# Attention step: the row maxima turned by one matmul, the values' later parts joined, the sums turned sooner

## The chip, the core and the metric

One Trainium2 chip, one of its cores. The metric is the time of one execution on the device in microseconds (us), lower is better. The core has five engines that run side by side, each with its own list of instructions in a fixed order: TensorE (matmuls; PE in the rows), VectorE (DVE), ScalarE (ACT), GpSimd (POOL) and SyncE (SP), which issues most DMAs. They hold each other up through semaphores.

## The reference

Four layers run one after the other over a tensor of 4 sequences of 512 tokens, 128 wide. Each layer normalises `x`, computes a sequence mixer `s` and a gated expert network `g`, and adds `s * g` to `x`. The layers' mixers are a retention, a causal attention, a recurrent gate (minGRU) and another causal attention. The change touches the two attentions alone, which share one code. In short, for one layer:

```
q, k, v = split_heads(xn @ W)          # 16 heads of 8 channels, 512 tokens
scores  = q @ k.T / sqrt(8), causal
p       = softmax(scores)              # over the keys
s       = concat_heads(p @ v) @ W_out
g       = silu(experts(xn))
x       = x + s * g
```

## The kernel before

The kernel is written by hand: each engine's order of work is the order of the code, and every wait is a semaphore. `attend_tensor`, `attend_vector`, `attend_scalar`, `attend_gpsimd` and `attend_sync` are the attention's five parts, and `run` is 0 for the first attention and 1 for the second.

The work is cut into 16 groups of 4 heads of one sequence (`GROUPS`). A group passes through four stages, and a step `t` of the loop has one stage of each of four groups in it: A of group `t`, M of group `t-1`, B of group `t-2`, O of group `t-3`. So there are 19 steps, of which those from 3 to 15 have all four; steps 16 to 18 have no A. Steps 3 to 14 run in a loop of four steps a turn.

Stage A makes the scores with the queries in the rows, to find each row's maximum. TensorE fills banks of PSUM in 11 fills (`FILLS`: fill 0 is the first 128 queries of 4 heads, fills 1 and 2 two heads each of the next 128, fills 3 to 10 one head each). VectorE reduces each fill to negated maxima (line 1475) into `neg_max`. I call that reduction n. The fills take three banks in turn (`FILL_BANKS`), so a fill waits until the reduction of the bank's last user is done: fill 0 for reduction 9 of the step before, fill 1 for reduction 10.

Stage M splits the maxima in three bf16 parts on POOL (lines 1234 to 1242), once all 11 reductions are done. TensorE turns them into rows by matmuls with an identity (`stage_m`, line 1353), one for each 128 queries, into bank 3. ScalarE copies them to `max_rows` (line 1551) and SyncE moves these by a DMA into rows of the stack of queries (line 1201), so that the next scores come with the maximum taken off.

Stage B makes the scores again with the keys in the rows, in 10 units (`UNITS`: x 0 to 3, y 4 to 7, c 8 and 9), and ScalarE takes the exponential of each (line 1564) into `prob`; I call these unit n and exponential n. The units take three banks in turn too. Then `prob` is multiplied by the values (`values`, line 1360), with a column of ones that makes the sums of the softmax, into bank 7. That is done in parts: the first (`values_first`) for the x units, the second (`values_second`) for the y units, and the last (`values_last`) for the c units. The first part stands behind block 6, the second at the end of the step, the last behind block 1 of the next step.

Stage O copies bank 7 to `o_T` on ScalarE (line 1571, "the sums"), which stands between exponentials 2 and 3. TensorE turns it into bank 3 (`stage_o`, line 1390, "the turn"), after ScalarE has read the maxima out of that bank. VectorE takes the reciprocal (line 1487) and multiplies (line 1490).

TensorE's order in a step is that of the loop at its end. A block n is fill n and unit n, whose matmuls alternate (`both`; lines 1311, 1330 and 1333 are a unit's, 1283, 1288 and 1291 a fill's). VectorE's order is reductions 0 to 7, the sums of stage O, reductions 8 to 10:

```
                    if n == 1 and st.has["O"]:
                        values_last(st)
                    if n == 4 and st.has["M"]:
                        stage_m(st)
                    if n == 6 and st.has["B"]:
                        values_first(st)
                    if n == 7 and st.has["O"]:
                        stage_o(st)
                if st.has["B"]:
                    values_second(st)
```

ScalarE's order is exponentials 0 to 2, the sums, exponentials 3 and 4, the maxima (`rows`), exponentials 5 to 9.

Of the kernel before, what the change touches and what calls it, by code (L numbers as in the profile page):

```python
# [12 lines left out]
P = 128  # L13
D = 128
BATCH, SEQ = 4, 512
T = BATCH * SEQ
TILES = T // P
BT = SEQ // P
# [3 lines left out]
BF16 = mybir.dt.bfloat16  # L22
I32 = mybir.dt.int32
U32 = mybir.dt.uint32
ALU = mybir.AluOpType
ACT = mybir.ActivationFunctionType
# [103 lines left out]
def build(nc, a, out, scratch):  # L130
    ctx = ExitStack()
    with ctx:
# [6 lines left out]
        banks = ctx.enter_context(nc.psum_tensor("banks", [P, 8, 512], F32))  # L139
# [878 lines left out]
        at = Region(0, LATE)  # L1018
# [6 lines left out]
        out_bias = at("out_bias", [P, P])  # L1025
        v_all = at("v_all", [P, TILES, D])
        v_now = at("v_now", [P, 4, BT, 4, D1 + 1])
        neg_max = at("neg_max", [P, 2, BT, 4])

        max_rest = at("max_rest", [P, BT, 4])  # L1030
        max_parts = at("max_parts", [P, BT, 3, 4], BF16)
        max_rows = at("max_rows", [3 * 4, SEQ], BF16)
        o_T = at("o_T", [P, SEQ])
        o_rec = at("o_rec", [P, BT, 4])
        oT = at("oT", [P, 2, SEQ])
# [8 lines left out]
        identb = masks[:, 0:P]  # L1044
# [28 lines left out]
        at_own = sem("at_own")  # L1073
        at_reciprocal = sem("at_reciprocal")
        at_max_split = sem("at_max_split")
        at_max_turned = sem("at_max_turned")
        at_max_rows = sem("at_max_rows")
# [144 lines left out]
        def attend_gpsimd(pool, run, fetches):  # L1222
            OWN = 4

            for t in range(GROUPS + 3):
                st = Step(t, None, run)
                if st.has["M"]:
                    made = OWN * (t - 1)

                    pool.wait_ge(at_max, st.count(NF * t, NF))  # L1230
                    if t > 1 or run:
                        pool.wait_ge(at_max_turned, st.count(t - 1, 1))
                    rest = neg_max[:, (t - 1) % 2, :, :]
                    pool.tensor_copy(max_parts[:, :, 0, :], rest).then_inc(at_own, 1)  # L1234
                    pool.wait_ge(at_own, st.count(made + 1, OWN))
                    pool.tensor_tensor(max_rest, rest, max_parts[:, :, 0, :], ALU.subtract).then_inc(at_own, 1)
                    pool.wait_ge(at_own, st.count(made + 2, OWN))
                    pool.tensor_copy(max_parts[:, :, 1, :], max_rest).then_inc(at_own, 1)
                    pool.wait_ge(at_own, st.count(made + 3, OWN))
                    pool.tensor_tensor(max_rest, max_rest, max_parts[:, :, 1, :], ALU.subtract).then_inc(at_own, 1)  # L1240
                    pool.wait_ge(at_own, st.count(made + 4, OWN))
                    pool.tensor_copy(max_parts[:, :, 2, :], max_rest).then_inc(at_max_split, 1)
                if 3 <= t < GROUPS - 1:
                    pool.wait_ge(at_values, st.count(t - 2, 1))
                    values_of(pool, (t - 3) // 4 + 1, (t - 3) % 4)
                for _ in range(3 if 1 <= t < GROUPS else 0):
                    next(fetches, None)
# [19 lines left out]
        def attend_tensor(pe, run, steps):  # L1267
# [79 lines left out]
            def stage_m(st):  # L1347

                if st.t > 3 or run:
                    pe.wait_ge(at_o_read, st.count(st.t - 3, 1) if st.t > 3 else GROUPS)  # L1350
                pe.wait_ge(at_max_split, st.count(st.t, 1))
                for qt in range(BT):
                    ins = pe.matmul(banks[0:3 * 4, 3, qt * P:(qt + 1) * P], max_parts[:, qt, :, :].rearrange("p n h -> p (n h)"),
                                    identb, start=True, stop=True)
                ins.then_inc(at_max_turned, 1)

            def values(slot, parts, done):
                for kt, col in parts:
# [12 lines left out]
                    pe.wait_ge(at_oT_copied, st.count(st.t - 2, 1))  # L1371
                values((st.t - 2) % 4, ((0, 0),), at_values_x)

            def values_second(st):
                pe.wait_ge(at_exp, st.count(NU * (st.t - 2) + 8, NU))
                values((st.t - 2) % 4, ((1, 512), (3, 896)), at_values_y)

            def values_last(st):

                pe.wait_ge(at_exp, st.count(NU * (st.t - 2), NU))  # L1380
                values((st.t - 3) % 4, ((2, 1024),), at_values)

            def stage_o(st):
# [9 lines left out]
            for st in steps:  # L1393
                for n in range(NF):
                    both(st, n)
                    if n == 1 and st.has["O"]:
                        values_last(st)
                    if n == 4 and st.has["M"]:
                        stage_m(st)
                    if n == 6 and st.has["B"]:  # L1400
                        values_first(st)
                    if n == 7 and st.has["O"]:
                        stage_o(st)
                if st.has["B"]:
                    values_second(st)
                if run == 1 and st.t >= GROUPS:
                    experts3_tensor(pe, EXPERTS3_TILES[st.t - GROUPS])

# [56 lines left out]
        def attend_vector(dve, step, run, steps):  # L1465

            def stage_a(st, which):
                for n in which:
                    qt, first, heads = FILLS[n]
                    bank, length = FILL_BANKS[n], (qt + 1) * P  # L1470
                    dve.wait_ge(at_scores_a, st.count(NF * st.t + n + 1, NF))
                    if n == 0 and (st.t > 1 or run):

                        dve.wait_ge(at_max_split, st.count(st.t - 1, 1) if st.t > 1 else GROUPS)
                    dve.tensor_reduce(neg_max[:, st.t % 2, qt, first:first + heads],  # L1475
                                      banks[:, bank, 0:heads * length].rearrange("p (g l) -> p g l", g=heads),
                                      X, ALU.max, negate=True).then_inc(at_max, 1)

# [16 lines left out]

            for st in steps:
                if st.has["A"]:
                    stage_a(st, range(0, 8))
                if st.has["O"]:
                    stage_o(st)  # L1500
                if st.has["A"]:
                    stage_a(st, range(8, NF))
                if run == 0 and st.t == GROUPS:
                    gate_vector(dve, step, 1)
                if run == 0 and st.t == GROUPS + 2:
                    gate_silu_vector(dve, step, 1)
                if run == 1 and st.t == GROUPS:
                    routing_vector(dve, step, 3, read=False)
                if run == 1 and st.t >= GROUPS:
                    experts3_vector(dve, EXPERTS3_TILES[st.t - GROUPS])  # L1510
                if run == 1 and st.t == GROUPS + 2:

                    attention_bias_vector(dve, 0)
                    attention_bias_vector(dve, 1)
                    experts3_vector(dve, EXPERTS3_TILES[-1])
# [30 lines left out]
        def attend_scalar(act, run, steps):  # L1546
            def rows(st):
                if st.t > 1 or run:
                    act.wait_ge(at_max_moved, st.count(16 * (st.t - 1), 16))
                act.wait_ge(at_max_turned, st.count(st.t, 1))  # L1550
                act.activation(max_rows, banks[0:3 * 4, 3, :], ACT.Copy).then_inc(at_max_rows, 1)

            def exponential(st, n):
                kind, e = UNITS[n]
# [866 lines left out]
```

## Time and profile before

| | |
|---|---|
| median of 3 runs | 1054.42 us (1050.68 to 1055.22) |
| the profiled execution | 1054.25 us |
| its span, from the first to the last instruction | 1052.6 us |
| TensorE busy | 782.4 us, 74% of the span |
| VectorE busy | 653.0 us, 62% |
| ScalarE busy | 446.7 us, 42% |
| POOL busy | 310.3 us, 29% |
| mean granted clock of TensorE | 0.837 of full |

The two attentions are the stretches from about 400 to 545 us and from about 858 to 1012 us. Busy shares of the whole span mix stages with different limits, so the stage has to be read by itself: which wait ends last there. The starts of matmuls that overlap are modelled, so in order of time the row that counts is the one at which a wait ends.

### The profile page before, as it was taken

The page shows a single profiled execution, that of the slowest core. Times are in us where ns is not written, and L with a number is a line of the kernel's source. Part 1 is how long each engine was busy: PE and PEld are TensorE (multiplying, and loading weights), DVE is VectorE, ACT ScalarE, POOL GpSimd, SP SyncE. Part 2 cuts the span into 40 slices and gives each one's busy share as a digit, 9 for nine tenths or more (in the row PEclk, how much of TensorE's full clock was granted, in tenths as well). Part 3 has the DMA queues.
Part 4 walks back from the last instruction along what each step waited for, and adds up shares of the span by engine and source line. Part 5 has one row for each costly group of instructions (what it writes and reads, how often), then busy time and mean ns, then how long its engine had stood idle before and what let it go on. Part 6 is the DMA issues. An engine that isn't in the chain of part 4 may idle for free.

```text
span 1052.6 us, 19028 instructions
## 1 busy us (share of the span) xinstructions
PE 782.4 (74%) x6304; PEld 521.6 (50%) x6305; DVE 653.0 (62%) x1135; ACT 446.7 (42%) x954; POOL 310.3 (29%) x450
## 2 busy tenths in 40 slices
PE   3868877245078997999976556879744799999985
PEld 3446544242078974555545336756433565555442
DVE  3612566857324356888854642455796978888678
ACT  3212222240044634777765103342244127777753
POOL 2511544327601013543101471176511111111001
PEclk9889999658579896999985777985675959999998
DMA  9943000003613325332100014221420552222001
GB/s 335 320 134 121 18 15 11 9 16 135 204 41 98 72 80 108 81 79 67 37 1 1 28 50 140 69 61 27 123 61 15 179 133 57 54 56 52 2 1 40
DMA packets 72305, 82.42 MB, mean 78 GB/s; under 512 B 9664, under 2 KB 55872, under 8 KB 72000
## 3 DMA queue, kind: packets, MB, share of 16 engines
q1 hardware_dynamic: 64736, 64.22, 21.3%
q0 software_dynamic: 7520, 17.58, 5.7%
q8 instruction: 27, 0.44, 0.2%
q14 instruction: 22, 0.18, 0.1%
HBM read 47.30 MB, written 34.08 MB: 77 GB/s over the span
## 4 chain that ended last, share of the span: by engine, by line
PE 50%; DVE 18%; issue 10%; POOL 8%; ACT 7%; DMA 4%; SPq 2%; ACTq 1%; DVEq 0%; POOLq 0%
POOL rows_in L803 7%; PE banks L1360 7%; PE banks L1311 5%; PE banks L1684 4%; PE banks L1283 3%; PE banks L1691 3%; PE banks L628 2%; PE banks L889 2%; PE banks L2126 2%; PE banks L1390 2%; ACT arena L1564 2%; PE banks L373 2%; PE banks L1827 2%; PE banks L1820 2%; PE banks L1288 2%
## 5 line engine op out<-in xcount | busy, mean ns | idle before, releaser
L1475 DVE TENSOR_REDUCE arena<-banks 128x1 f32<-128x384 f32 (+3 forms) x352 | 207.5, 636 | 48.9 <-PE banks L1291 45.8
L1564 ACT ACTIVATE arena<-banks 128x512 f32<-128x512 f32 x320 | 178.1, 596 | 77.3 <-PE banks L1333 76.7
L1283 PE MATMUL banks<-arena 56*128 56x384 bf16 (+3 forms) x512 | 131.0, 321 | 2.9 <-DVE arena L1475 1.2
L1311 PE MATMUL banks<-arena 56*128 56x384 bf16 (+3 forms) x512 | 118.9, 304 | 13.1 <-DMA arena<-arena 6.8
L803 POOL DMA_INDIRECT rows_in<-xn,slots x80 | 83.0, 1038 | 79.1 <-DVE slots L756 39.6
L1288 PE MATMUL banks<-masks 64*128 64x128 bf16 (+2 forms) x352 | 90.4, 257 | 0.0
L813 POOL DMA_INDIRECT arena<-rows_out,slots x80 | 81.8, 1023 | 22.3 <-issue 22.0
L1360 PE MATMUL banks<-arena 128*9 128x512 f32 (+3 forms) x1024 | 86.8, 434 | 0.0
L1333 PE MATMUL banks<-masks 64*128 64x256 bf16 (+1 forms) x320 | 79.6, 249 | 0.0
L1311 PEld LDWEIGHTS banks<-arena 56*128 56x128 bf16 x512 | 38.8, 94 | 77.5 <-ACT arena L1564 54.1
L1291 PE MATMUL banks<-masks 64*128 64x64 bf16 (+2 forms) x352 | 73.9, 210 | 0.0
L1725 DVE TENSOR_TENSOR arena<-banks,arena 128x512 f32<-128x512 f32 x40 | 27.7, 693 | 73.0 <-PE banks L1684 73.0
L1330 PE MATMUL banks<-masks 64*128 64x128 bf16 (+1 forms) x320 | 67.0, 209 | 0.0
L1234 POOL CAST arena<-arena 128x16 bf16<-128x16 f32 x32 | 6.3, 198 | 189.6 <-DVE arena L1475 189.6
L1684 PE MATMUL banks<-arena 128*128 128x128 f32 x320 | 46.7, 295 | 13.3 <-ACT arena L1748 6.8
L1684 PEld LDWEIGHTS banks<-arena 128*128 128x128 f32 x320 | 43.3, 211 | 14.0 <-ACT arena L1748 7.0
L1283 PEld LDWEIGHTS banks<-arena 56*128 56x128 bf16 x512 | 41.7, 99 | 14.2 <-DVE arena L1475 8.1
L245 POOL TENSOR_TENSOR rstd<-var,minus_half 128x4 f32<-128x4 f32 x16 | 18.0, 1127 | 102.0 <-DVE var L180 102.0
L253 PE MATMUL banks<-const,xn 128*128 128x128 f32 x64 | 17.6, 433 | 39.2 <-ACT xn L218 24.9
L1691 PE MATMUL banks<-arena 128*128 x320 | 41.9, 276 | 0.0
L1291 PEld LDWEIGHTS banks<-masks 64*128 64x128 bf16 x352 | 35.9, 102 | 11.3 <-issue 6.1
L1748 ACT ACTIVATE arena<-arena 128x512 f32 x40 | 24.3, 618 | 39.4 <-issue 39.4
(291 smaller groups left out, 1757.3 us busy)
## 6 DMA issues: line engine op xcount, KB each, us to landing
arena<-q_rows SPq DMA_DIRECT2D x32, 224.0 KB
arena<-k_rows SPq DMA_DIRECT2D x32, 224.0 KB
rows_out<-arena POOLq DMA_DIRECT2D x22, 256.0 KB, 3.1
arena<-in_L_ffn_W SPq DMA_DIRECT2D x16, 256.0 KB, 3.3
rows_in<-zeros SPq DMA_DIRECT2D x1, 3072.0 KB, 18.3
q_rows<-arena SPq DMA_DIRECT2D x8, 384.0 KB, 2.4
k_rows<-arena SPq DMA_DIRECT2D x8, 384.0 KB, 3.6
arena<-rows_in SPq DMA_DIRECT2D x12, 256.0 KB, 3.1
```

The lines of the kernel that those rows point to most:

```text
L803: pool.indirect_dma_start(out=rows_in[layer], out_offset=bass.IndirectOffsetOnAxis(ap=slots[:, k, t:t + 1].bitcast(U32), axis=0), in_=xn[: ...
L813: pool.indirect_dma_start(out=fetched[layer][:, k, t, :], out_offset=None, in_=rows_out[layer], in_offset=bass.IndirectOffsetOnAxis(ap=slo ...
L1283: pe.matmul(banks[:, bank, g * length:(g + 1) * length], stack_q[rows_at, h, qt * P:(qt + 1) * P], stack_k[rows_at, h, 0:length], start=(g ...
L1288: pe.matmul(blocks[:, :, length - P:length], ident_half[half, 0, :], later_half[half, 0, 0:heads, :], start=False, stop=False)
L1291: pe.matmul(blocks[:, :, length - P // 2:length], ident_half[half, 1, :], later_half[half, 1, 0:heads, P // 2:P], start=False, stop=True). ...
L1311: pe.matmul(banks[:, bank, col:col + SEQ - kt * P], stack_k[rows_at, h, kt * P:(kt + 1) * P], stack_q[rows_at, h, kt * P:SEQ], start=start ...
L1333: pe.matmul(blocks, ident_half[half, 1, :], earlier_half[half, 1, 0:count, :], start=False, stop=True)\
L1360: ins = pe.matmul(banks[32 * e:32 * e + D1 + 1, 7, kt * P:SEQ], v_now[:, slot, kt, e, :], prob[:, e, col:col + SEQ - kt * P], start=(kt == ...
L1475: dve.tensor_reduce(neg_max[:, st.t % 2, qt, first:first + heads], banks[:, bank, 0:heads * length].rearrange("p (g l) -> p g l", g=heads) ...
L1564: act.activation(to, scores, ACT.Exp).then_inc(at_exp, 1)
L1684: ins = pe.matmul(banks[:, 1 + k % 4, c * P:(c + 1) * P], w1_now[:, k % 4, c * P:(c + 1) * P], rowsT[:, k // 4 % 2, k % 4, :], start=True, ...
L1691: ins = pe.matmul(banks[:, 5 + k // 4 % 2, (k % 4) * D:(k % 4 + 1) * D], hidT[:, k % 4, c * P:(c + 1) * P], w2_all[:, bass.ds(experts[k], ...
```

## The change

`max_parts` is laid out as part, head, block of queries, so that all 48 columns (3 parts of 4 heads of 4 blocks) go through one matmul of 128 columns instead of four with 12 weights each. `max_rows` is then 48 rows of 128 instead of 12 of 512; the DMA behind it has the same order of elements. VectorE writes `neg_max` in that layout, with the block innermost.

The second and the last part of the values become one piece, `values_rest`, behind block 1 of the next step, which waits for all exponentials of the step before. The turn of stage O moves ahead of block 7 on TensorE, right behind the first part, and VectorE's share of stage O moves ahead of reduction 7.

```diff
--- before.py
+++ after.py
@@ -1025,11 +1025,11 @@
         out_bias = at("out_bias", [P, P])
         v_all = at("v_all", [P, TILES, D])
         v_now = at("v_now", [P, 4, BT, 4, D1 + 1])
-        neg_max = at("neg_max", [P, 2, BT, 4])
-
-        max_rest = at("max_rest", [P, BT, 4])
-        max_parts = at("max_parts", [P, BT, 3, 4], BF16)
-        max_rows = at("max_rows", [3 * 4, SEQ], BF16)
+        neg_max = at("neg_max", [P, 2, 4, BT])
+
+        max_rest = at("max_rest", [P, 4, BT])
+        max_parts = at("max_parts", [P, 3, 4, BT], BF16)
+        max_rows = at("max_rows", [3 * 4 * BT, P], BF16)
         o_T = at("o_T", [P, SEQ])
         o_rec = at("o_rec", [P, BT, 4])
         oT = at("oT", [P, 2, SEQ])
@@ -1231,15 +1231,15 @@
                     if t > 1 or run:
                         pool.wait_ge(at_max_turned, st.count(t - 1, 1))
                     rest = neg_max[:, (t - 1) % 2, :, :]
-                    pool.tensor_copy(max_parts[:, :, 0, :], rest).then_inc(at_own, 1)
+                    pool.tensor_copy(max_parts[:, 0, :, :], rest).then_inc(at_own, 1)
                     pool.wait_ge(at_own, st.count(made + 1, OWN))
-                    pool.tensor_tensor(max_rest, rest, max_parts[:, :, 0, :], ALU.subtract).then_inc(at_own, 1)
+                    pool.tensor_tensor(max_rest, rest, max_parts[:, 0, :, :], ALU.subtract).then_inc(at_own, 1)
                     pool.wait_ge(at_own, st.count(made + 2, OWN))
-                    pool.tensor_copy(max_parts[:, :, 1, :], max_rest).then_inc(at_own, 1)
+                    pool.tensor_copy(max_parts[:, 1, :, :], max_rest).then_inc(at_own, 1)
                     pool.wait_ge(at_own, st.count(made + 3, OWN))
-                    pool.tensor_tensor(max_rest, max_rest, max_parts[:, :, 1, :], ALU.subtract).then_inc(at_own, 1)
+                    pool.tensor_tensor(max_rest, max_rest, max_parts[:, 1, :, :], ALU.subtract).then_inc(at_own, 1)
                     pool.wait_ge(at_own, st.count(made + 4, OWN))
-                    pool.tensor_copy(max_parts[:, :, 2, :], max_rest).then_inc(at_max_split, 1)
+                    pool.tensor_copy(max_parts[:, 2, :, :], max_rest).then_inc(at_max_split, 1)
                 if 3 <= t < GROUPS - 1:
                     pool.wait_ge(at_values, st.count(t - 2, 1))
                     values_of(pool, (t - 3) // 4 + 1, (t - 3) % 4)
@@ -1349,10 +1349,8 @@
                 if st.t > 3 or run:
                     pe.wait_ge(at_o_read, st.count(st.t - 3, 1) if st.t > 3 else GROUPS)
                 pe.wait_ge(at_max_split, st.count(st.t, 1))
-                for qt in range(BT):
-                    ins = pe.matmul(banks[0:3 * 4, 3, qt * P:(qt + 1) * P], max_parts[:, qt, :, :].rearrange("p n h -> p (n h)"),
-                                    identb, start=True, stop=True)
-                ins.then_inc(at_max_turned, 1)
+                pe.matmul(banks[0:3 * 4 * BT, 3, 0:P], max_parts.rearrange("p n h t -> p (n h t)"),
+                          identb, start=True, stop=True).then_inc(at_max_turned, 1)
 
             def values(slot, parts, done):
                 for kt, col in parts:
@@ -1371,13 +1369,10 @@
                     pe.wait_ge(at_oT_copied, st.count(st.t - 2, 1))
                 values((st.t - 2) % 4, ((0, 0),), at_values_x)
 
-            def values_second(st):
-                pe.wait_ge(at_exp, st.count(NU * (st.t - 2) + 8, NU))
-                values((st.t - 2) % 4, ((1, 512), (3, 896)), at_values_y)
-
-            def values_last(st):
+            def values_rest(st):
 
                 pe.wait_ge(at_exp, st.count(NU * (st.t - 2), NU))
+                values((st.t - 3) % 4, ((1, 512), (3, 896)), at_values_y)
                 values((st.t - 3) % 4, ((2, 1024),), at_values)
 
             def stage_o(st):
@@ -1394,15 +1389,13 @@
                 for n in range(NF):
                     both(st, n)
                     if n == 1 and st.has["O"]:
-                        values_last(st)
+                        values_rest(st)
                     if n == 4 and st.has["M"]:
                         stage_m(st)
                     if n == 6 and st.has["B"]:
                         values_first(st)
-                    if n == 7 and st.has["O"]:
+                    if n == 6 and st.has["O"]:
                         stage_o(st)
-                if st.has["B"]:
-                    values_second(st)
                 if run == 1 and st.t >= GROUPS:
                     experts3_tensor(pe, EXPERTS3_TILES[st.t - GROUPS])
 
@@ -1472,7 +1465,7 @@
                     if n == 0 and (st.t > 1 or run):
 
                         dve.wait_ge(at_max_split, st.count(st.t - 1, 1) if st.t > 1 else GROUPS)
-                    dve.tensor_reduce(neg_max[:, st.t % 2, qt, first:first + heads],
+                    dve.tensor_reduce(neg_max[:, st.t % 2, first:first + heads, qt],
                                       banks[:, bank, 0:heads * length].rearrange("p (g l) -> p g l", g=heads),
                                       X, ALU.max, negate=True).then_inc(at_max, 1)
 
@@ -1495,11 +1488,11 @@
 
             for st in steps:
                 if st.has["A"]:
-                    stage_a(st, range(0, 8))
+                    stage_a(st, range(0, 7))
                 if st.has["O"]:
                     stage_o(st)
                 if st.has["A"]:
-                    stage_a(st, range(8, NF))
+                    stage_a(st, range(7, NF))
                 if run == 0 and st.t == GROUPS:
                     gate_vector(dve, step, 1)
                 if run == 0 and st.t == GROUPS + 2:
@@ -1548,7 +1541,7 @@
                 if st.t > 1 or run:
                     act.wait_ge(at_max_moved, st.count(16 * (st.t - 1), 16))
                 act.wait_ge(at_max_turned, st.count(st.t, 1))
-                act.activation(max_rows, banks[0:3 * 4, 3, :], ACT.Copy).then_inc(at_max_rows, 1)
+                act.activation(max_rows, banks[0:3 * 4 * BT, 3, 0:P], ACT.Copy).then_inc(at_max_rows, 1)
 
             def exponential(st, n):
                 kind, e = UNITS[n]
```

The order of the built programs, by engine, at three places. In these rows `arena` is the block of SBUF that holds the stacks, `prob` and the rest, `banks` is PSUM, `masks` holds the identities, and a line number is that of the program that the row is from.

TensorE at the end of a step, before: fill 10 (it has no unit), the second part, then the first matmul of the next step's block 0.

```order
L1280 REGISTER_ALU
L1283 MATMUL banks<-arena 128x512
L1288 MATMUL banks<-masks 128x128
L1291 MATMUL banks<-masks 128x64
L1360 MATMUL banks<-arena 9x384 x4
L1360 MATMUL banks<-arena 9x128 x4
L1304 REGISTER_ALU
L1308 REGISTER_ALU
L1311 MATMUL banks<-arena 128x512
```

The same place now, then the end of block 1, where the joined parts stand:

```order
L1283 MATMUL banks<-arena 128x512
L1288 MATMUL banks<-masks 128x128
L1291 MATMUL banks<-masks 128x64
L1304 REGISTER_ALU
L1308 REGISTER_ALU
L1311 MATMUL banks<-arena 128x512
```

```order
L1283 MATMUL banks<-arena 128x256
L1333 MATMUL banks<-masks 128x128
L1288 MATMUL banks<-masks 128x2x128
L1291 MATMUL banks<-masks 128x2x64
L1358 MATMUL banks<-arena 9x384 x4
L1358 MATMUL banks<-arena 9x128 x4
L1358 MATMUL banks<-arena 9x256 x4
```

The 8 matmuls of the second part (the rows of 9x384 and 9x128, 4 each; the trace records each of them twice) left the place between fill 10 and block 0, and stand ahead of the last part behind block 1.

TensorE after block 6, before: the first part, block 7, the turn.

```order
L1360 MATMUL banks<-arena 9x512 x4
L1308 REGISTER_ALU
L1311 MATMUL banks<-arena 128x384
L1280 REGISTER_ALU
L1283 MATMUL banks<-arena 128x512
L1311 MATMUL banks<-arena 128x128
L1288 MATMUL banks<-masks 128x128
L1330 MATMUL banks<-masks 128x2x64
L1291 MATMUL banks<-masks 128x64
L1333 MATMUL banks<-masks 128x2x128
L1390 MATMUL banks<-const,arena 128x128 x4
```

And now, with block 7 behind the turn:

```order
L1358 MATMUL banks<-arena 9x512 x4
L1385 MATMUL banks<-const,arena 128x128 x4
L1308 REGISTER_ALU
L1311 MATMUL banks<-arena 128x384
L1280 REGISTER_ALU
L1283 MATMUL banks<-arena 128x512
L1311 MATMUL banks<-arena 128x128
L1288 MATMUL banks<-masks 128x128
```

The turn, 4 matmuls, went ahead of the fill and the unit of block 7, with nothing left between it and the first part.

VectorE before, reductions 6 to 9 with the sums between 7 and 8:

```order
L1471 REGISTER_ALU
L1475 TENSOR_REDUCE arena<-banks 128x1
L1471 REGISTER_ALU
L1475 TENSOR_REDUCE arena<-banks 128x1
L1482 REGISTER_ALU
L1487 RECIPROCAL arena<-banks 128x16
L1490 ISA
L1490 TENSOR_TENSOR squares<-banks,arena 128x4x32
L1471 REGISTER_ALU
L1475 TENSOR_REDUCE arena<-banks 128x1
L1471 REGISTER_ALU
L1475 TENSOR_REDUCE arena<-banks 128x1
```

And now, with the sums between 6 and 7:

```order
L1464 REGISTER_ALU
L1468 TENSOR_REDUCE arena<-banks 128x1
L1475 REGISTER_ALU
L1480 RECIPROCAL arena<-banks 128x16
L1483 ISA
L1483 TENSOR_TENSOR squares<-banks,arena 128x4x32
L1464 REGISTER_ALU
L1468 TENSOR_REDUCE arena<-banks 128x1
L1464 REGISTER_ALU
L1468 TENSOR_REDUCE arena<-banks 128x1
```

The reciprocal and the multiplication went ahead of reduction 7, so that four reductions follow them in a step where three did.

## Rows read from the trace of the kernel before

**Rows 1.** Engines' busy time in one step, share of clock, DMA share, GB/s.
```profile
core 0: us, PE busy (x) PEld busy (x) DVE busy (x) ACT busy (x) POOL busy (x), PEclk, DMA share, GB/s
...
469.70:478.07 8.37, 8.20 (x119) 4.39 (x117) 6.94 (x14) 6.31 (x13) 4.18 (x10) 1.00 0.32 80
```

**Rows 2.** TensorE in order of time, one step: start, duration (us), line, operation.
```profile
472.15 0.66 PE L1390 MATMUL banks<-const,arena 128*128 128x128 f32 x4
...
473.75 1.05 PE L1360 MATMUL banks<-arena 128*9 128x384 f32 x16
474.74 0.39 PE L1311 MATMUL banks<-arena 56*128 56x512 bf16 x1
...
475.38 0.28 PE L1283 MATMUL banks<-arena 56*128 56x256 bf16 x1
...
475.87 0.62 PE L1360 MATMUL banks<-arena 128*9 128x256 f32 x8
476.42 0.39 PE L1311 MATMUL banks<-arena 56*128 56x512 bf16 x1
...
477.52 0.39 PE L1353 MATMUL banks<-masks,arena 128*12 128x128 bf16 x4
...
478.56 0.33 PE L1311 MATMUL banks<-arena 56*128 56x384 bf16 x1 [0.17 <-ACT arena L1564]
...
479.05 1.05 PE L1360 MATMUL banks<-arena 128*9 128x512 f32 x8
480.03 0.33 PE L1311 MATMUL banks<-arena 56*128 56x384 bf16 x1
...
480.51 0.66 PE L1390 MATMUL banks<-const,arena 128*128 128x128 f32 x4
```

**Rows 3.** VectorE, the same step.
```profile
472.17 0.69 DVE L1475 TENSOR_REDUCE arena<-banks 128x1 f32<-128x512 f32 x1 [0.88 <-PE banks L1291]
472.84 0.26 DVE L1487 RECIPROCAL arena<-banks 128x16 f32<-128x16 f32 x1
...
473.45 1.88 DVE L1475 TENSOR_REDUCE arena<-banks 128x1 f32<-128x512 f32 x3
475.63 4.03 DVE L1475 TENSOR_REDUCE arena<-banks 128x4 f32<-128x512 f32 x7 [0.30 <-PE banks L1291]
```

**Rows 4.** Who waited for whom, 430 to 523 us: total, times, longest.
```profile
PEld banks L1283 <- DVE arena L1475: 2.8, 11, 0.3
```

**Rows 5.** ScalarE, the same step.
```profile
473.33 1.09 ACT L1564 ACTIVATE arena<-banks 128x512 f32<-128x512 f32 x2 [0.48 <-PE banks L1333]
...
476.93 0.60 ACT L1564 ACTIVATE arena<-banks 128x512 f32<-128x512 f32 x1 [0.52 <-PE banks L1333]
...
477.90 1.09 ACT L1564 ACTIVATE arena<-banks 128x512 f32<-128x512 f32 x2
478.86 0.57 ACT L1551 ACTIVATE arena<-banks 12x512 bf16<-12x512 f32 x1
```

**Rows 6.** POOL in the same step, its last piece of the split; then SyncE's DMA.
```profile
476.51 0.20 POOL L1242 CAST arena<-arena 128x16 bf16<-128x16 f32 x1
...
479.45 0.73 SPq L1201 DMA_DIRECT2D arena<-arena  x1
```

**Rows 7.** DMA issues: size, median us from issue to landing.
```profile
k_rows<-arena SPq DMA_DIRECT2D x8, 128.0 KB, 3.8
```

**Rows 8.** ScalarE, end of the first attention.
```profile
541.70 1.91 ACT L980 ACTIVATE xn<-g_out 128x2048 f32<-128x2048 f32 x1
543.52 0.58 ACT L1571 ACTIVATE arena<-banks 128x512 f32<-128x512 f32 x1
```

**Rows 9.** Windows, L1820 alone: PE, PEld, clock; then all engines, columns as in rows 1.
```profile
688.15:691.61 3.46, 3.46 (x32) 3.38 (x31) 0.98 0.01 2
720.23:726.85 6.62, 6.62 (x32) 6.54 (x31) 0.50 0.00 0
...
124.89:148.78 23.89, 18.13 (x122) 10.22 (x122) 16.33 (x27) 6.70 (x13) 10.33 (x9) 1.00 0.06 16
```

## The prediction

> **What bounds the kernel now.** I looked first at the busy time of each engine in one steady attention step, then at that step's instructions in order of time on TensorE, VectorE and ScalarE, then at who waits for whom, and last at POOL, the queues and the ends of the stage.
>
> In a step TensorE is busy for 8.20 of 8.37 us at the full granted clock, VectorE for 6.94, ScalarE for 6.31 [rows 1]. By that alone TensorE is the bound and any matmul removed is time won. The order of time says more. One step runs from a turn of the sums to the next, 472.15 to 480.51, 8.36 us [rows 2]. Follow it from the end of the turn, 472.15 + 0.66 = 472.81, which I call E:
>
> - VectorE starts its reciprocal at 472.84 and its next reduction, that of fill 8, at 473.45: the sums cost it 0.61. Reductions 8, 9 and 10 take 1.88 together, which is 0.60 from one start to the next and 0.68 for the last, and end at 475.33 [rows 3].
> - TensorE's first matmul of the next fill 1 starts at 475.38, 0.05 later [rows 2]. That is no accident: fill 0 uses the bank of fill 9 and fill 1 that of fill 10, so each waits for that reduction, and the waits show TensorE held by VectorE there once a step, 2.8 us in 11 times [rows 4]. So **VectorE already ends this piece of the step**, though TensorE looks dense: the values' second part (473.75 to 474.74, 0.99) is work that fits beside the reductions.
> - From fill 1 TensorE goes on by itself: last part of the values at 475.87, block 2 at 476.42. Block 6 starts at 478.56 after an idle 0.17 that ScalarE ends [rows 2]; ScalarE ran exponential 2 at 476.93, then the copy of the sums, then exponential 3 at 477.90 [rows 5].
> - First part at 479.05, block 7 at 480.03, turn at 480.51, its end 481.17 [rows 2].
>
> Added up from E: 2.57 to fill 1, 0.49, 0.55, 2.14, 0.49, 0.98, 0.48, 0.66, in all 8.36. That is the step. Two waits are in it: VectorE's before fill 1, ScalarE's before block 6.
>
> **The change part by part.**
>
> *One matmul instead of four for the maxima.* The four take 0.39 us [rows 2], so three fewer save at most 0.29 and at least nothing. They stand between blocks 4 and 5, inside the stretch from block 2 to block 6 that ScalarE ends: exponential 2 starts when unit 2 is there, the sums and exponential 3 follow, and none of this starts earlier. TensorE only reaches block 6 sooner and waits 0.17 plus the saving. I take 0, hidden by ScalarE's chain; without that cover it would be a gain.
>
> *ScalarE's copy of the turned maxima*, 48x128 instead of 12x512: between nothing and its whole 0.57 saved [rows 5]. It stands after exponential 4, behind the one that block 6 waits for, and ended at 479.43, 1.08 before the turn that waits for it; with block 7's 0.48 no longer between them 0.60 is left. I take 0.
>
> *The DMA of the maxima* now reads 48 rows of 256 B. It is issued at 479.45, 0.89 after block 6 [rows 6]. Its landing isn't shown; the longest of the near ones, 128 KB to DRAM against its 12 KB, takes 3.8 [rows 7]. By the chain below, the wait behind it may take 3.8 before it costs anything: 0, with no room at the far bound.
>
> *POOL's split of the maxima* starts from reduction 10; its last step began at 476.51, 1.18 after that reduction [rows 3, 6]. It is wanted at the end of block 4. The reductions end 0.60 later in the new step, but block 4 is later still by 1.59. So 0.
>
> *The turn behind the first part.* TensorE's sum of work is the same, but VectorE's order changes: the sums now stand ahead of reduction 7, and wait for the turn. In the old order reduction 7 ran while TensorE turned (472.17 to 472.86 beside 472.15 to 472.81 [rows 2, 3]). Now VectorE sits idle until E and then has four reductions, not three, before fill 1 may start: +0.60. On the other side block 7 comes after the turn and leaves the chain from E to E: -0.48.
>
> *The second part into the next step.* Its wait for an exponential at the step's end goes, but it cost nothing: no idle time stands before 473.75 [rows 2]. What goes too is the 0.99 us of work beside which VectorE caught up. TensorE now reaches fill 0 early: block 7, 0.48, and blocks 8 to 10, 0.94 from E to 473.75, bring it there 1.42 after E; fill 0 may start after reduction 9, 0.03 + 0.61 + 0.60 + 0.60 + 0.68 + 0.05 = 2.57 after E. The 0.99 is done behind block 1 instead, where the chain runs on TensorE: +0.99. The block also waits for exponential 9, which will long be over: before, the last pair ended at 474.42 [rows 5], and VectorE's wait leaves still more room.
>
> The new step, from E: reduction 10 ends at 0.03 + 0.61 + 3 x 0.60 + 0.68 = 3.12, fill 1 at 3.17, values at 3.66, block 2 at 3.66 + 0.99 + 0.55 = 5.20, block 6 at 7.34, first part at 7.83, turn at 8.81, end 9.47. Against 8.36 this is **+1.11 a step**, which is +0.60 +0.99 -0.48.
>
> Steps 3 to 15 are full ones, 12 whole distances in each of the two attentions: 24 x 1.11 = 26.6. Going into step 3 the second part loses its cover as well, but VectorE has no sums in step 2: +0.99 - 0.48, about 0.5, twice: 1.0. In steps 16 to 18 there are no fills, so nothing waits for reductions. The second part then falls behind the last exponential; in the first attention it is hidden, since ScalarE's gate keeps the last copy of the sums until 543.52 anyway [rows 8]. What is left there is exponentials 7 to 9, later by the turn: between 0 and 1 us each, I take 0.5, twice: 1.0. Sum 28.6. The profiled execution took 1054.25 us for its span of 1052.6; it stands 0.17 under the median of the three runs shown, 1054.42. 1054.25 + 28.6 gives **1082.9, said as 1083**.
>
> A rule to weigh: the row gives TensorE 98% and VectorE 83% of the step [rows 1]. The Trainium skill, page "Perfetto Trace Analysis", section "Identifying the Most-Contended Engine", holds that TensorE's matmul busy share is no fair measure of its limit, while occupancy is one for VectorE. By the busy share alone the sum would be a gain of up to 26 x 0.29 = 7.5 us; by the rule VectorE is the engine to watch, and the sum is the one above. By that rule the trace agrees: VectorE is waited for in each step [rows 4].
>
> **The rivals.**
>
> *TensorE is the only bound (faster).* If the reductions kept up without the cover, only the shorter turn of the maxima would be left, up to 0.29 a step, in 26 steps 7.5: 1047. For it: 98% busy [rows 1]. Against: TensorE waits for reductions even with the cover [rows 4]. It decides if VectorE's way from E to reduction 9 is under the 1.42 that TensorE takes; it is 2.52. Chance 0.06.
>
> *Only one of the two costs is paid.* Should reduction 7 be free to run as before, 0.99 - 0.48 = 0.51 a step is left, 12 + 2: 1068. Should the second part hide in TensorE's new wait, 0.60 - 0.48 = 0.12 a step, 3 + 2: 1059. For it: 1.1 us of wait lies right there. Against: orders on both engines are fixed, and fill 1 stands ahead of the values. Chance 0.08, half of it at each.
>
> *The clock falls.* TensorE will wait twice in each step. The granted clock was 0.98 and 0.50 of full where the same 32 matmuls took 3.46 and 6.62 us [rows 9], a factor 1.91; a third of the 24 steps at the low level, 8.20 x 0.91 more each, would add 60: 1143. Against: between 124.89 and 148.78 TensorE was busy for 18.13 of 23.89 us, 76%, and the clock stayed full [rows 9]; the new step would have 8.2 less 0.3 of 9.47, 83%. Chance 0.06. The Trainium skill, page "TensorE: Matmul & The Clock Gate", section "A second HAM failure mode: psum-queue depth-cycling", tells of a kernel whose short idling between groups of matmuls cost it the clock again and again, which is this rival; the stretch just named speaks against it.
>
> *That the change doesn't do what it says* is ruled out by the order of the instructions, which shows each piece.
>
> **How the numbers follow.** Forecast 0.80: 1083, by itself 1074 to 1092 (step longer by 0.75 to 1.45, the ends by 0 to 3). The range reaches down over the upper half of the second rival, 1068 with the same spread, to 1064, and up to 1094; left out are the first rival, half of the second, the clock and a tail of the forecast, together 0.2. A measurement of this kernel can tell about 0.5%, 5.3 us, from no change. Faster by more: 0.06, the first rival, rounded up to 0.07 for a gain I haven't seen. Within: the 1059 case, 0.04, up to 0.05. Slower: the rest, 0.88.
>
> **What would show it.** Right: distances of 9.4 to 9.5 us from turn to turn; VectorE idle from the end of reduction 6 to the end of the turn, where it now reduces fill 7, and again after reduction 1; TensorE held by VectorE about 1 us before fill 0; 16 + 8 matmuls of the values in one piece; no gain from the single matmul, with a wait for ScalarE of 0.3 to 0.4 before block 6. Wrong: distances near 8.3 with no wait before fill 0; near 8.9 if one term is missing; a granted clock under 1.00 in the steady steps.

## The result and the profile after

The changed kernel takes 1078.55 us, median of 4 runs (1077.0 to 1080.52), against 1053.54 for the kernel before: a ratio of 1.0233 with a 95% interval of 1.0208 to 1.0259, 25.0 us slower. The profiled execution took 1078.41 us, its span is 1076.7; before it was 1052.6. The mean granted clock is 0.843, before 0.837, and in both kernels it is full through the full steps of both attentions, so the clock is not where the time went.

One step after, TensorE in order of time, from turn to turn (start, duration in us, line, operation, idle time before it and who ended it; the lines of this kernel are up to 7 smaller, 1385 for the turn and 1358 for the values):

```profile
477.29 0.66 PE L1385 MATMUL banks<-const,arena 128*128 128x128 f32 x4
477.88 0.33 PE L1311 MATMUL banks<-arena 56*128 56x384 bf16 x1
...
479.13 0.28 PE L1311 MATMUL banks<-arena 56*128 56x256 bf16 x1 [0.30 <-ACT arena L1557]
...
479.83 0.38 PE L1311 MATMUL banks<-arena 56*128 56x512 bf16 x1
480.52 0.23 PE L1283 MATMUL banks<-arena 56*128 56x128 bf16 x1 [0.32 <-DVE arena L1468]
...
481.12 0.28 PE L1283 MATMUL banks<-arena 56*128 56x256 bf16 x1
...
481.61 1.49 PE L1358 MATMUL banks<-arena 128*9 128x384 f32 x24
483.03 0.39 PE L1311 MATMUL banks<-arena 56*128 56x512 bf16 x1
...
484.12 0.24 PE L1352 MATMUL banks<-masks,arena 128*48 128x128 bf16 x1
484.29 0.33 PE L1311 MATMUL banks<-arena 56*128 56x384 bf16 x1
...
485.17 0.33 PE L1311 MATMUL banks<-arena 56*128 56x384 bf16 x1 [0.32 <-ACT arena L1557]
...
485.65 1.05 PE L1358 MATMUL banks<-arena 128*9 128x512 f32 x8
486.63 0.66 PE L1385 MATMUL banks<-const,arena 128*128 128x128 f32 x4
```

From 477.29 to 486.63 it is 9.34 us, where 472.15 to 480.51 was 8.36 [rows 2]. Most distances of a full step are 9.34 or 9.35. From the first turn of the full steps to the last the 12 distances of each attention have grown by 11.71, so 23.4 of the span's 24.1 us lie there.

Beside it VectorE in the same step:

```profile
477.98 0.26 DVE L1480 RECIPROCAL arena<-banks 128x16 f32<-128x16 f32 x1 [1.06 <-PE banks L1385]
...
478.59 2.47 DVE L1468 TENSOR_REDUCE arena<-banks 128x1 f32<-128x512 f32 x4
481.37 1.29 DVE L1468 TENSOR_REDUCE arena<-banks 128x4 f32<-128x512 f32 x2 [0.30 <-PE banks L1291]
483.63 2.64 DVE L1468 TENSOR_REDUCE arena<-banks 128x2 f32<-128x512 f32 x5 [0.97 <-PE banks L1291]
487.33 0.26 DVE L1480 RECIPROCAL arena<-banks 128x16 f32<-128x16 f32 x1 [1.06 <-PE banks L1385]
```

The idle time before a turn's reciprocal, 1.06, is new: reduction 7, which stood there [rows 3], is now one of the four that take 2.47 behind the sums. The other new idle time is 0.97 before reduction 2, while TensorE does 24 matmuls of the values in one piece. The waits of the stage, from 430 to 533 us, say the same (total, times, longest):

```profile
DVE arena L1480 <- PE banks L1385: 11.7, 11, 1.1
...
PEld banks L1283 <- DVE arena L1468: 8.9, 21, 0.7
```

Eleven steps lie in this stretch. VectorE waits for the turn in each of them, and TensorE for VectorE 8.9 us on this row, where it was 2.8 in as many steps [rows 4].

### The profile page after: what moved, and what is told of

Same layout as the page of the kernel before. It is cut to its first block, busy times and chain, and to the rows that moved or that the text cites. A ratio compares the mean times of both kernels' runs of the same rounds, so it can differ in the third digit from the quotient of the medians.

```text
span 1076.7 us, 18836 instructions
## 1 busy us (share of the span) xinstructions
PE 784.2 (73%) x6208; PEld 525.9 (49%) x6209; DVE 651.1 (60%) x1135; ACT 438.9 (41%) x954; POOL 313.6 (29%) x450
## 4 chain that ended last, share of the span: by engine, by line
PE 45%; DVE 23%; issue 11%; POOL 8%; ACT 7%; DMA 3%; ACTq 1%; DVEq 0%; SPq 0%; POOLq 0%
POOL rows_in L803 7%; PE banks L1358 7%; DVE arena L1468 4%; PE banks L1677 4%; PE banks L1684 3%; PE banks L1283 3%; PE banks L1311 3%; ACT arena L1557 2%; PE banks L628 2%; PE banks L889 2%; PE banks L1385 2%; PE banks L1820 2%; PE banks L373 2%; PE banks L1813 2%; PE banks L2119 2%
## 5 line engine op out<-in xcount | busy, mean ns | idle before, releaser
L1468 DVE TENSOR_REDUCE arena<-banks 128x1 f32<-128x384 f32 (+3 forms) x352 | 205.2, 635 | 46.5 <-PE banks L1291 45.9
L1557 ACT ACTIVATE arena<-banks 128x512 f32<-128x512 f32 x320 | 180.5, 600 | 111.9 <-PE banks L1333 109.2
L1283 PE MATMUL banks<-arena 56*128 56x384 bf16 (+3 forms) x512 | 132.4, 323 | 13.3 <-DVE arena L1468 11.3
L1311 PE MATMUL banks<-arena 56*128 56x384 bf16 (+3 forms) x512 | 121.9, 307 | 24.5 <-ACT arena L1557 19.6
L1358 PE MATMUL banks<-arena 128*9 128x512 f32 (+3 forms) x1024 | 81.9, 437 | 0.7 <-ACT arena L1557 0.7
L1311 PEld LDWEIGHTS banks<-arena 56*128 56x128 bf16 x512 | 42.6, 94 | 63.2 <-ACT arena L1557 35.4
L1283 PEld LDWEIGHTS banks<-arena 56*128 56x128 bf16 x512 | 41.9, 99 | 30.8 <-DVE arena L1468 23.0
```

The lines of the kernel that those rows point to most:

```text
L1283: pe.matmul(banks[:, bank, g * length:(g + 1) * length], stack_q[rows_at, h, qt * P:(qt + 1) * P], stack_k[rows_at, h, 0:length], start=(g ...
L1311: pe.matmul(banks[:, bank, col:col + SEQ - kt * P], stack_k[rows_at, h, kt * P:(kt + 1) * P], stack_q[rows_at, h, kt * P:SEQ], start=start ...
L1358: ins = pe.matmul(banks[32 * e:32 * e + D1 + 1, 7, kt * P:SEQ], v_now[:, slot, kt, e, :], prob[:, e, col:col + SEQ - kt * P], start=(kt == ...
L1468: dve.tensor_reduce(neg_max[:, st.t % 2, first:first + heads, qt], banks[:, bank, 0:heads * length].rearrange("p (g l) -> p g l", g=heads) ...
L1557: act.activation(to, scores, ACT.Exp).then_inc(at_exp, 1)
```

## The experiments

**One part of the change at a time.** Four kernels ran on one chip with the kernel before, which took 1054.33 us (median of 13 runs).

*The single matmul alone*: the new layout of the maxima with nothing else of the change.

```diff
-                for qt in range(BT):
-                    ins = pe.matmul(banks[0:3 * 4, 3, qt * P:(qt + 1) * P], max_parts[:, qt, :, :].rearrange("p n h -> p (n h)"),
-                                    identb, start=True, stop=True)
-                ins.then_inc(at_max_turned, 1)
+                pe.matmul(banks[0:3 * 4 * BT, 3, 0:P], max_parts.rearrange("p n h t -> p (n h t)"),
+                          identb, start=True, stop=True).then_inc(at_max_turned, 1)
```

> The kernel before with the maxima turned by one matmul and nothing else of the change. Theory: worth nothing, since ScalarE ends the wait before block 6; step still 8.36 us, TensorE's idle time before block 6 grows from 0.17 to about 0.32, time as before within 3 us. Rival (TensorE is the bound): three matmuls fewer are about 0.17 us a step, 26 steps, 4 us faster.

Measured: 1055.44 us (10 runs), ratio 1.0009, interval 0.9987 to 1.0031. TensorE:

```profile
478.37 0.24 PE L1352 MATMUL banks<-masks,arena 128*48 128x128 bf16 x1
...
479.41 0.33 PE L1311 MATMUL banks<-arena 56*128 56x384 bf16 x1 [0.32 <-ACT arena L1562]
...
479.90 1.04 PE L1358 MATMUL banks<-arena 128*9 128x512 f32 x8
```

The step is still 8.36. The wait before block 6 is 0.32 where it was 0.17 [rows 2], and from block 6 to the first part it is 0.49 as ever. So the single matmul is worth nothing here, and the reason given is borne out.

*The turn and the sums alone*: four matmuls, and the second part at the step's end.

```diff
-                    if n == 7 and st.has["O"]:
+                    if n == 6 and st.has["O"]:
                         stage_o(st)
...
-                    stage_a(st, range(0, 8))
+                    stage_a(st, range(0, 7))
                 if st.has["O"]:
                     stage_o(st)
                 if st.has["A"]:
-                    stage_a(st, range(8, NF))
+                    stage_a(st, range(7, NF))
```

> The kernel before with the turn behind the first part and VectorE's sums ahead of reduction 7; four matmuls, second part at the step's end as before. Theory, from the rows of the changed kernel: unit 9 now waits for exponential 7, so fill 10 is out at 1.88 us after the turn's end; second part 0.99, block 0, fill 1 at 3.52 instead of 2.57; step 8.36 + 0.95 - 0.48 = 8.83, 24 steps, 11 us slower, near 1065. Rival (it costs only what the prediction gave it, one reduction less block 7, 0.12 a step): 3 us slower, near 1057.

Measured: 1067.03 us (4 runs), ratio 1.0131, interval 1.0114 to 1.0147. TensorE:

```profile
472.56 0.66 PE L1390 MATMUL banks<-const,arena 128*128 128x128 f32 x4
...
474.39 0.28 PE L1311 MATMUL banks<-arena 56*128 56x256 bf16 x1 [0.30 <-ACT arena L1564]
...
475.18 1.05 PE L1360 MATMUL banks<-arena 128*9 128x384 f32 x16
...
477.21 0.62 PE L1360 MATMUL banks<-arena 128*9 128x256 f32 x8
...
481.37 0.66 PE L1390 MATMUL banks<-const,arena 128*128 128x128 f32 x4
```

The distance is 8.81, 0.44 more than before, against 8.83 worked out. The theory holds and the rival is out: with the second part (475.18) in its old place it is TensorE, not VectorE, that is late. From 425 to 525 us TensorE never waits for a reduction there, where the kernel before did so once a step [rows 4]. Its block 9 waits 0.30 for exponential 7 (at 474.39), because the turn no longer stands between unit 7 and unit 9.

*The second part alone*: joined to the last, with the turn, the sums and the matmuls as before.

```diff
-            def values_second(st):
-                pe.wait_ge(at_exp, st.count(NU * (st.t - 2) + 8, NU))
-                values((st.t - 2) % 4, ((1, 512), (3, 896)), at_values_y)
-
-            def values_last(st):
+            def values_rest(st):
 
                 pe.wait_ge(at_exp, st.count(NU * (st.t - 2), NU))
+                values((st.t - 3) % 4, ((1, 512), (3, 896)), at_values_y)
                 values((st.t - 3) % 4, ((2, 1024),), at_values)
...
-                if st.has["B"]:
-                    values_second(st)
```

> The kernel before with the second part joined to the last one in the next step; turn, sums and four matmuls as before. Theory: VectorE still lets fill 1 go 2.57 us after the turn, the joined block is 1.42 long instead of 0.55, so 0.87 a step, 24 steps, 21 us slower, near 1075, with TensorE held by VectorE before fill 0 for near 1 us. Rival (the second part hides in the wait that it leaves behind): within 3 us of the kernel before.

Measured: 1073.76 us (4 runs, 1069.76 to 1075.21), ratio 1.0179, interval 1.0153 to 1.0204. TensorE:

```profile
478.81 0.66 PE L1387 MATMUL banks<-const,arena 128*128 128x128 f32 x4
...
481.44 0.23 PE L1283 MATMUL banks<-arena 56*128 56x128 bf16 x1 [0.75 <-DVE arena L1470]
...
482.53 1.49 PE L1360 MATMUL banks<-arena 128*9 128x384 f32 x24
...
488.04 0.66 PE L1387 MATMUL banks<-const,arena 128*128 128x128 f32 x4
```

The distance is 9.23, 0.87 more than before, as worked out. VectorE holds fill 0 for 0.75 (481.44), and the 0.99 us that used to stand in this wait is done behind block 1 as part of the piece at 482.53. It didn't hide there. The two alone cost 0.44 and 0.87 a step, together 0.98, so they don't add up. The 0.44 is TensorE's own way to fill 1 with the second part still in it; once that part has left, VectorE is the later one again. Behind the joined part the rest of the change costs only 9.34 - 9.23 = 0.11, which is what the prediction's chain had for the turn and the sums, 0.60 - 0.48 = 0.12.

*VectorE's sums back behind reduction 7*, all else as in the changed kernel:

```diff
-                    stage_a(st, range(0, 7))
+                    stage_a(st, range(0, 8))
                 if st.has["O"]:
                     stage_o(st)
                 if st.has["A"]:
-                    stage_a(st, range(7, NF))
+                    stage_a(st, range(8, NF))
```

> The changed kernel with VectorE's sums behind reduction 7 again, as before the change, the turn staying behind the first part. Theory: reduction 7 then waits for fill 7, which now comes after the turn, and the sums stand behind it; fill 1 at 3.66 us after the turn's end instead of 3.17, step 9.83 instead of 9.34, 12 us slower than the changed kernel, near 1090. Rival (the place of VectorE's sums is what the change lost by): faster than the changed kernel by 0.1 to 0.6 a step, 1064 to 1076.

Measured: 1098.39 us (4 runs), ratio to the kernel before 1.0423, interval 1.0405 to 1.044. That is 44 us over it, where the changed kernel is 25 over. The rival is out: what the change lost by is not that the sums went ahead of reduction 7, for with the turn where it is, that is the better of the two places. Most distances are 9.75 or 9.76, 0.41 more than in the changed kernel (0.49 was worked out), in 24 distances 10 us. The other 9 I had not expected. Three distances of each attention are 11.3, about 1.5 longer each. TensorE in one of these steps, up to the values:

```profile
463.00 0.28 PE L1311 MATMUL banks<-arena 56*128 56x256 bf16 x1 [0.30 <-ACT arena L1557]
...
464.81 0.23 PE L1283 MATMUL banks<-arena 56*128 56x128 bf16 x1 [0.74 <-DVE arena L1468]
...
465.89 2.72 PE L1358 MATMUL banks<-arena 128*9 128x384 f32 x24
```

and in the step after the next, where the values took their usual time:

```profile
485.84 0.23 PE L1283 MATMUL banks<-arena 56*128 56x128 bf16 x1 [0.73 <-DVE arena L1468]
...
486.92 1.49 PE L1358 MATMUL banks<-arena 128*9 128x384 f32 x24
```

The 24 matmuls of the values took 2.72 us in the first, 1.49 in the second. The windows of the first, with the granted clock (PEclk):

```profile
core 0: us, PE busy (x) PEld busy (x) DVE busy (x) ACT busy (x) POOL busy (x), PEclk, DMA share, GB/s
466.00:469.40 3.40, 3.40 (x33) 1.47 (x29) 0.95 (x2) 0.49 (x2) 1.13 (x5) 0.50 0.48 111
469.40:472.80 3.40, 3.18 (x40) 1.63 (x37) 2.56 (x5) 3.10 (x7) 2.65 (x3) 1.00 0.14 39
```

The clock was 0.50 of full here and full again behind it: 1.2 GHz for 3.4 us. This is the third rival of the prediction, in a kernel that waits only a little more than the changed one; there the clock was full through both attentions' full steps.

**What lies free behind the waits.** Four more kernels ran on one chip, with the kernel before at 1054.26 us (median of 11 runs). The question was what the single matmul is worth when ScalarE's wait before block 6 is gone. That wait can be had sooner: exponential 3 needs only unit 3, and stands behind the copy of the sums for no reason of its own.

```diff
-                    for n in range(3):
+                    for n in range(4):
                         exponential(st, n)
                 if st.has["O"]:
                     sums(st)
                 if st.has["B"]:
-                    for n in range(3, 5):
+                    for n in range(4, 5):
                         exponential(st, n)
```

*ScalarE's new order alone*, with four matmuls:

> The kernel before, all four matmuls of the maxima kept, with exponential 3 ahead of the copy of the sums on ScalarE. Theory: block 6 waits for exponential 3, which now ends 0.48 us sooner; the idle 0.17 before block 6 goes and nothing else is late, step 8.36 to 8.19, 24 steps, 4 us faster, near 1050. Rival (the first part then waits for the sums instead, or VectorE's reductions hold fill 6): no change.

Measured: 1046.53 us (6 runs), ratio 0.9922, interval 0.9904 to 0.9941. TensorE:

```profile
476.99 0.39 PE L1353 MATMUL banks<-masks,arena 128*12 128x128 bf16 x4
477.31 0.33 PE L1311 MATMUL banks<-arena 56*128 56x384 bf16 x1
...
477.60 0.27 PE L1333 MATMUL banks<-masks 64*128 64x256 bf16 x1
...
477.71 0.38 PE L1311 MATMUL banks<-arena 56*128 56x384 bf16 x2
...
478.18 1.05 PE L1360 MATMUL banks<-arena 128*9 128x512 f32 x8
```

The mechanism is right, and the size is twice what I had: most distances are 8.03, a gain of 0.33 where the idle time was 0.17. The rows explain it. From block 5 to block 6 it is 0.40 here (477.31 to 477.71), and was 0.72 with the wait (in the changed kernel it is 0.88, 484.29 to 485.17). A wait costs what the starts show, not what the idle time shows: idle time counts from the recorded end of the matmul ahead (the last of block 5, 0.27 us long, to 477.87), and the next start lies well ahead of that end when nothing waits (477.71). The section on the profile before calls the starts modelled. It is the ends that the profile models, and the starts agree with the whole times here: 24 x 0.33 is 7.9 us, and 7.7 were gained.

*The same with the single matmul:*

> The same with the maxima turned by one matmul. Theory: with ScalarE's wait gone the cover over the three matmuls is gone too, and they are worth their own 0.16 a step; step 8.03, 8 us faster than the kernel before, near 1046, where one matmul alone was worth nothing. Rival (the single matmul is worth nothing anywhere, since another wait takes its place): as without it, near 1050.

Measured: 1044.42 us (6 runs), ratio 0.9912, interval 0.989 to 0.9934. The times don't tell it from the kernel without; the distances do, 7.97 against 8.03. TensorE, then ScalarE, in one step:

```profile
474.60 0.24 PE L1352 MATMUL banks<-masks,arena 128*48 128x128 bf16 x1
474.76 0.33 PE L1311 MATMUL banks<-arena 56*128 56x384 bf16 x1
...
475.16 0.32 PE L1311 MATMUL banks<-arena 56*128 56x384 bf16 x1
...
475.73 1.05 PE L1358 MATMUL banks<-arena 128*9 128x512 f32 x8
```

```profile
474.01 1.08 ACT L1562 ACTIVATE arena<-banks 128x512 f32<-128x512 f32 x2 [0.52 <-PE banks L1333]
474.98 0.61 ACT L1569 ACTIVATE arena<-banks 128x512 f32<-128x512 f32 x1
475.46 0.62 ACT L1562 ACTIVATE arena<-banks 128x512 f32<-128x512 f32 x1
```

From the turn of the maxima to block 5 it is 0.16 (474.60 to 474.76), where it was 0.32 with four (476.99 to 477.31). So the three matmuls are worth 0.16 by themselves, and 0.06 of it reached the step. Between block 6 and the first part it is 0.57 now, and was 0.47: the copy of the sums ends at 474.98 + 0.61 = 475.59, and the first part, which needs bank 7 free, follows 0.14 later, at 475.73. That this copy is the new wait is read from these rows and not shown by an experiment; I have not taken it away. Theory and rival are each half right.

*VectorE's sums behind reduction 10*, added to that:

```diff
-                    stage_a(st, range(0, 8))
+                    stage_a(st, range(0, NF))
                 if st.has["O"]:
                     stage_o(st)
-                if st.has["A"]:
-                    stage_a(st, range(8, NF))
```

> The same again with VectorE's sums behind reduction 10. Theory: reductions 8 to 10 run 0.2 us sooner, VectorE no longer ends the wait before fills 0 and 1, a further 0.05 to 0.1 a step, step near 7.95, 10 us faster than the kernel before, near 1044. Rival (the reductions were never late enough to matter): as without it, near 1046.

Measured: 1042.34 us (6 runs), ratio 0.9879, interval 0.9856 to 0.9902, 12 us under the kernel before and the fastest of all. VectorE:

```profile
471.35 0.69 DVE L1473 TENSOR_REDUCE arena<-banks 128x1 f32<-128x512 f32 x1 [0.58 <-PE banks L1291]
472.43 1.89 DVE L1473 TENSOR_REDUCE arena<-banks 128x1 f32<-128x512 f32 x3 [0.38 <-PE banks L1291]
474.23 0.25 DVE L1485 RECIPROCAL arena<-banks 128x16 f32<-128x16 f32 x1
...
474.83 3.83 DVE L1473 TENSOR_REDUCE arena<-banks 128x4 f32<-128x512 f32 x7
```

Most distances are 7.88, 0.09 less; two of the 12 in each attention are 8.04 to 8.15. The three reductions behind reduction 7 now start at 472.43, as soon as fill 8 is there, and the sums (474.23) lie behind them. TensorE's wait for VectorE before a fill, from 430 to 523 us:

```profile
PEld banks L1283 <- DVE arena L1473: 0.9, 4, 0.3
```

In the kernel ahead of it this was 2.8 us in 11 times, once a step. So the theory holds. The times of this kernel and the one ahead of it overlap by their intervals; the step tells them apart.

*The changed kernel with ScalarE's new order:*

> The changed kernel with exponential 3 ahead of the copy of the sums. Theory: the idle 0.32 before block 6 goes, all of it, step 9.34 to 9.02, 8 us faster than the changed kernel, near 1071; the waits for VectorE stay, so it is still slower than the kernel before by 17. Rival (VectorE's waits grow by what ScalarE's shrink): as the changed kernel, near 1079.

Measured: 1067.87 us (4 runs), ratio to the kernel before 1.0125, interval 1.01 to 1.015. TensorE, from turn to turn:

```profile
474.88 0.66 PE L1385 MATMUL banks<-const,arena 128*128 128x128 f32 x4
...
483.83 0.66 PE L1385 MATMUL banks<-const,arena 128*128 128x128 f32 x4
```

Most distances are 8.95, 0.39 less than 9.34 where 0.32 was expected; the wait shown and the wait paid differ as above. It is still slower than the kernel before, which is what the theory says: the waits for VectorE stay.

## Why the prediction came out as it did

- *VectorE ends the way to fill 1.* Right. From the turn's end, 477.29 + 0.66 = 477.95, the reciprocal stands at 0.03, the first of four reductions at 0.64, fill 1 at 3.17, the values at 3.66: each as the chain had it.
- *The second part is paid in full behind block 1.* Right in kind, mis-sized: the chain gave the joined parts 0.99 + 0.55 = 1.54, and they took 1.42 (481.61 to 483.03). A piece of values costs something of its own beside its columns. By an estimate from [rows 2], 256 columns take 0.55 and 512 take 0.98 (479.05 to 480.03), so 256 more cost 0.43 and about 0.12 is left for the piece; the joined 768 columns (384, 128 and 256) then make 1.41. As one piece they pay that 0.12 once. It is nearly all that separates the step of 9.47 from the measured 9.34, and 24 x 0.12 is 2.9 of the 4.4 us between 1082.9 and the measured 1078.55.
- *From block 2 to block 6 ScalarE decides.* Right: 483.03 to 485.17 is 2.14 as before, and the single matmul alone changed nothing.
- *TensorE reaches fill 0 at 1.42.* Wrong, without consequence here. Block 9 waits 0.30 for exponential 7 (479.13), since the turn no longer lies between units 7 and 9; the step of the chain that took blocks 8 to 10 from the old order missed it. TensorE starts block 0 1.88 after the turn's end (479.83), and VectorE was later still: fill 0 follows at 2.57, as the chain had it. For this reason the sign of about 1 us before fill 0 did not show; the row at 480.52 has 0.32, and in the other full steps it is 0.16 to 0.55. In the experiment with the turn alone this wait of block 9 is what decides.
- *The ends of the attentions, 2.0.* Measured 0.7 net, the part of the 24.1 that the 24 distances leave. It is a balance of larger pieces: the three distances after the last full step grew by 2.0 in the first attention (8.51, 8.51 and 6.88, before 7.95, 7.80 and 6.12) and by 0.5 in the second, where 0.5 each was given. The stretches ahead of the first attention's first turn, between the two attentions' turns and behind the last turn became 0.7, 0.2 and 0.9 us shorter, so the other 1.0, for going into step 3, does not show at all. I gave these pieces no experiment, and their cause stays open; that the net is no further off than 1.3 us is luck.
- *The rivals.* TensorE as the only bound is out by the result and by the single matmul. One of two costs only: both are in the step, 0.87 for the second part and 0.11 for the turn and the sums. The clock did not fall in the changed kernel; it fell in the one with the sums put back.

## What to carry to other kernels

An engine can look fully busy while another one ends its waits: work that costs nothing where it stands may be hidden behind another engine's queue, and moving it to a place where its own engine ends the chain makes most of it visible (0.87 of 0.99 us here). Before a piece is moved, look at which reduction frees the bank that the next piece needs. A saving behind a cover is worth nothing until the cover goes, and then another wait may take most of it: 0.06 of 0.16 us reached the step here, and by the rows the copy of the sums took the rest.

## What the hardware showed that was not expected

A wait of TensorE costs more than its recorded idle time: 0.17 was shown and 0.33 came back when it was removed, 0.32 was shown and 0.39 came back.

The clock halved for 3.4 us at a time, three times an attention, in a kernel whose waits before fill 0 were 0.60 to 0.96 us in a step of 9.75, with waits of 0.2 to 0.3 us at two other places. It stayed full in the changed kernel with a step of 9.34, 0.16 to 0.55 before fill 0 and the same 0.3 us at two places. The length of that one wait is not what decides: with the second part alone joined, TensorE waited 0.56 to 0.98 before fill 0 in every step of 9.23, and the clock stayed full through both attentions. What separates these kernels is not settled.
